# Two pairs of a chunk get their low part from an adding DMA, and one pair fewer is multiplied in full fp32

## The edit

The kinds become `DPDWPDWA` and `PDWADPWP`: per chunk there are 5 P, 5 D, 2 A and 4 W pairs in layers 1 and 2, where there were 6 P, 5 D and 5 W. For an A pair ScalarE writes the high part and, in a second pass, the negated high part into the buffer of the low part; a DMA issued by GpSimd then adds the product to it in SBUF (512 KB). The orders of making and using are new, also in the first chunk, which had an order of its own. The ring of P shrinks from 3 to 2, A gets one of 2. The weights of the top layers are no longer loaded after the second chunk's feed but near the end, into tiles of the embeddings that are free by then, and the rounding of `wt2` comes later.

```diff
-KIND = {1: "PDWPPDWP", 2: "DPDWPWDW"}
+KIND = {1: "DPDWPDWA", 2: "PDWADPWP"}
-TAIL = [5, 6, 7]
+TAIL = [5, 7, 6]
-MADE = {1: list(range(PAIRS)), 2: [g for g in range(PAIRS) if g not in TAIL]}
-USE = {1: [2, 0, 1, 6, 3, 4, 5, 7], 2: [0, 1, 2, 3, 4]}
-TAIL_USE = [5, 7, 6]
-FIRST_MADE = [0, 3, 2, 1, 4, 6, 7, 5]
-FIRST_USE = [2, 0, 3, 6, 1, 4, 5, 7]
+MADE = {1: [0, 1, 7, 3, 2, 4, 6, 5], 2: [1, 0, 3, 4, 2]}
+USE = {1: [0, 3, 1, 6, 2, 4, 7, 5], 2: [1, 2, 0, 4, 3]}
+TAIL_USE = [5, 6, 7]
-RING = {"W": 4, "P": 3, "D": 2}
+RING = {"W": 4, "P": 2, "D": 2, "A": 2}
...
 # sync: the loads of the top layers
-            top = [(wt1_sb[:, :, :], ...), (wt1d_sb[:, :], ...), (dense_sb[:, :], ...), (bt1_sb[:, :], bt1),
-                   (wt2_sb[:, :, :], ...), (bt2_sb[:, :], bt2), (wt3_sb[:, :], wt3)]
-            for dst, src in top:
-                sp.dma_start(dst, src).then_inc(top_loaded, 16)
+            for dst, src in ((bt1_sb, bt1), (bt2_sb, bt2), (wt3_sb, wt3)):
+                sp.dma_start(dst[:, :], src).then_inc(top_loaded, 16)
...
+            tiles_free(CHUNKS - 2, 2)
+            sp.dma_start(dense_sb, ...).then_inc(top_loaded, 16)
+            sp.dma_start(wt1d_sb, ...).then_inc(top_loaded, 16)
+            sp.dma_start(wt1_sb, ...).then_inc(top_loaded, 16)
+            tiles_free(CHUNKS - 1, 4)
+            sp.dma_start(wt2_sb, ...).then_inc(wt2_loaded, 16)
...
 # gpsimd
+            def add_product(k):
+                pool.wait_ge(high_negated, 1)
+                pool.sem_inc(high_negated, -1)
+                pool.dma_start(alow[k][:, :, :], afull[:, k, :, :], accum_op=ALU.add
+                               ).then_inc(low_added[k], 16)
...
-                take_low(1, c, s, 0)
-                take_low(1, c, s, 3)
-                gather_two(half, early)
-                take_low(1, c, s, 4)
-                take_low(1, c, s, 7)
-                gather_two(half + early, half - early)
+                gather_two(half, 3)
+                take_low(1, c, s, 1)
+                add_product(slot(1, c, s, 7))
+                gather_two(half + 3, 1)
...
+                take_low(1, c, s, 4)
+                gather_three(0, 2)
+                if not starts_at_zero(c):
+                    take_low(2, c - 1, s - 1, 5)
+                    take_low(2, c - 1, s - 1, 7)
...
-                gather_three(0, 3)
-                take_low(2, c, s, 1)
-                gather_three(3, 1)
-                take_low(2, c, s, 4)
+                take_low(2, c, s, 0)
+                add_product(slot(2, c, s, 3))
+                gather_three(2, 2)
...
 # scalar
+            def split_off(layer, c, s, g):
+                n, k = number(layer, c, g), slot(layer, c, s, g)
+                act.wait_ge(made["A"], n + 1)
+                wait(act, used["A"], n - ARING + 1)
+                nc.scalar.copy(ahigh[k][:, :, :], afull[:, k, :, :])
+                nc.scalar.activation(alow[k][:, :, :], afull[:, k, :, :], ACT.Copy, scale=-1.0
+                                     ).then_inc(high_negated, 1)
...
 # vector, in a chunk
-                order, n = (FIRST_MADE, 6) if first else (MADE[1], 4)
-                layer1(c, s, turn, order[:n])
-                take_low(1, c, s, 1)
-                layer1(c, s, turn, order[n:])
-                take_low(1, c, s, 5)
+                layer1(c, s, turn, [0, 1, 7])
+                take_low(1, c, s, 0)
+                layer1(c, s, turn, [3, 2, 4, 6])
+                take_low(1, c, s, 2)
+                if not first:
+                    pool_kept01(c - 1, b)
+                layer1(c, s, turn, [5])
...
+                make(2, c, s, 1)
                 make(2, c, s, 0)
-                take_low(2, c, s, 0)
-                make(2, c, s, 2)
-                make(2, c, s, 3)
-                make(2, c, s, 4)
-                take_low(2, c, s, 2)
+                make(2, c, s, 3)
+                take_low(2, c, s, 1)
+                make(2, c, s, 4)
+                if not (isinstance(c, int) and c < 2):
+                    pool_kept2(c - 2, a)
+                make(2, c, s, 2)
+                take_low(2, c, s, 4)
...
 # tensor
-                        pe.wait_ge(low[kind], n + 1)
+                        if kind == "A":
+                            pe.wait_ge(low_added[k], 16 * (c + 1))
+                        else:
+                            pe.wait_ge(low[kind], n + 1)
```

More of the change, by code:

```diff
@@ L48 @@
 LOADED = 16
-TOP_LOADS = 7
-KIND = {1: "PDWPPDWP", 2: "DPDWPWDW"}
-ORDER = {n: {k: [g for g in range(PAIRS) if KIND[n][g] == k] for k in "WPD"} for n in (1, 2)}
+TOP_LOADS = 6
+KIND = {1: "DPDWPDWA", 2: "PDWADPWP"}
+ORDER = {n: {k: [g for g in range(PAIRS) if KIND[n][g] == k] for k in "WPDA"} for n in (1, 2)}
 SPLIT = {n: [g for g in range(PAIRS) if KIND[n][g] != "W"] for n in (1, 2)}
-TAIL = [5, 6, 7]
-MADE = {1: list(range(PAIRS)), 2: [g for g in range(PAIRS) if g not in TAIL]}
-USE = {1: [2, 0, 1, 6, 3, 4, 5, 7], 2: [0, 1, 2, 3, 4]}
-TAIL_USE = [5, 7, 6]
-FIRST_MADE = [0, 3, 2, 1, 4, 6, 7, 5]
-FIRST_USE = [2, 0, 3, 6, 1, 4, 5, 7]
+TAIL = [5, 7, 6]
+MADE = {1: [0, 1, 7, 3, 2, 4, 6, 5], 2: [1, 0, 3, 4, 2]}
+USE = {1: [0, 3, 1, 6, 2, 4, 7, 5], 2: [1, 2, 0, 4, 3]}
+TAIL_USE = [5, 6, 7]
 WARM_UP, KEEP_WARM = 4, 3
 L0_PAIRS = 2
-RING = {"W": 4, "P": 3, "D": 2}
-WRING, PRING, DRING = (RING[k] for k in "WPD")
+RING = {"W": 4, "P": 2, "D": 2, "A": 2}
+WRING, PRING, DRING, ARING = (RING[k] for k in "WPDA")
 UNROLL = 4
@@ L78 @@
         + [(0, g) for g in range(L0_PAIRS) if k == "W"]
-        + [(2, g) for g in MADE[2] if KIND[2][g] == k] for k in "WPD"}
+        + [(2, g) for g in MADE[2] if KIND[2][g] == k] for k in "WPDA"}
 assert all(len(TURN[k]) * UNROLL % RING[k] == 0 for k in "WPD")
+assert len(TURN["A"]) == ARING and not any(KIND[2][g] == "A" for g in TAIL)
 assert all([g for g in MADE[n] if KIND[n][g] == k] == [g for g in USE[n] if KIND[n][g] == k]
[L82 to L85, removed]
+           for n in (1, 2) for k in "WPDA")
 def shift(k, q):
@@ L182, in dlrm_tower @@
         whole = [sb(f"whole{s}", [128, PAIR, COLS]) for s in range(WRING)]
-        pfull = sb("pfull", [128, PRING, PAIR, COLS])
+        full = sb("full", [128, PRING + ARING, PAIR, COLS])
+        pfull, afull = full[:, 0:PRING, :, :], full[:, PRING:PRING + ARING, :, :]
         phigh = [sb(f"phigh{s}", [128, PAIR, COLS], fp32r) for s in range(PRING)]
         plow = [sb(f"plow{s}", [128, PAIR, COLS], fp32r) for s in range(PRING)]
+        ahigh = [sb(f"ahigh{s}", [128, PAIR, COLS], fp32r) for s in range(ARING)]
+        alow = [sb(f"alow{s}", [128, PAIR, COLS], fp32r) for s in range(ARING)]
         dhigh = [sb(f"dhigh{s}", [128, PAIR, COLS], fp32r) for s in range(DRING)]
@@ L205, in dlrm_tower @@
         bias = [sb(f"bias{n}_sb", [128, 1]) for n in range(3)]
-        wt1_sb = sb("wt1_sb", [128, 2, HID1])
-        wt1d_sb = sb("wt1d_sb", [PARTS * DENSE, HID1])
-        dense_sb = sb("dense_sb", [PARTS * DENSE, BATCH])
         bt1_sb = sb("bt1_sb", [128, HID1 // 128])
-        wt2_sb = sb("wt2_sb", [128, HID1 // 128, HID2])
         bt2_sb = sb("bt2_sb", [128, HID2 // 128])
         wt3_sb = sb("wt3_sb", [128, HID2 // 128])
-        parts = [nc.alloc_sbuf_tensor_at(f"parts{s}", [128, n, COLS], fp32r, offset=xsh_at[s])
-                 for s, n in enumerate((15, 4))]
+        PARTS_AT = (5, 0)
@@ L217, in spare @@
+        parts = [nc.alloc_sbuf_tensor_at(f"parts{s}", [128, n, COLS], fp32r,
+                                         offset=xsh_at[s] + PARTS_AT[s] * COLS * 4)
+                 for s, n in enumerate((11, 8))]
         def spare(s, first, tiles):
-            return parts[s][:, first:first + tiles, :]
-        wt1_high, wt1_low = spare(0, 0, 2), spare(0, 2, 2)
-        wt2_high, wt2_low = (spare(0, t, 2).rearrange("p t (v j) -> p (t v) j", v=2)
+            return parts[s][:, first - PARTS_AT[s]:first - PARTS_AT[s] + tiles, :]
@@ new lines, in dlrm_tower @@
+        wt1_sb = xsh[0][:, 0:2, :]
+        wt1d_sb = xsh[0][0:PARTS * DENSE, 2, :]
+        dense_sb = xsh[0][0:PARTS * DENSE, 3:5, :].rearrange("p t n -> p (t n)")
+        wt2_sb = xsh[1][:, 8:10, :].rearrange("p t (v j) -> p (t v) j", v=2)
+        dense_parts = spare(0, 5, 2).rearrange("p t n -> p (t n)")[0:PARTS * DENSE, :]
+        wt1d_parts = spare(0, 7, 1)[0:PARTS * DENSE, 0, :]
+        wt1_high, wt1_low = spare(0, 8, 2), spare(0, 10, 2)
+        wt2_high, wt2_low = (spare(1, t, 2).rearrange("p t (v j) -> p (t v) j", v=2)
@@ L222, in dlrm_tower @@
                              for t in (4, 6))
-        dense_parts = spare(0, 8, 2).rearrange("p t n -> p (t n)")[0:PARTS * DENSE, :]
-        wt1d_parts = spare(0, 10, 1)[0:PARTS * DENSE, 0, :]
-        pool_high, pool_low = ([spare(0, t, 2), spare(1, t - 11, 2)] for t in (11, 13))
+        pool_high, pool_low = ([spare(0, t, 2), spare(1, t - 12, 2)] for t in (12, 14))
         hid2 = xsh[1][:, 12:12 + 2 * BLOCKS2, :].rearrange("p (m h) n -> p m (h n)", h=2)
```

(127 more changed lines are left out.)

## The computation

```python
e = jnp.stack([tbl_f[ids[:, f]] for f in range(32)], axis=1)      # 1024 x 32 x 16, gathered
x0 = h = e
for i in range(3):                                                # W0, W1, W2 with 128 maps each
    z = (x0[:, :, None, :] * h[:, None, :, :]).reshape(B, F * G, E)
    y = relu(einsum('oc,bce->boe', W[i], z) + b[i][None, :, None])
    x_keep, h = (y[:, :half], y[:, half:]) if i != 2 else (y, y)
    xs.append(x_keep)
z = jnp.sum(jnp.concatenate(xs, axis=1), axis=2)                  # 1024 x 256
h = maximum(concatenate([z, dense_ctx], axis=1) @ W_top1 + b_top1, 0.0)
h = maximum(h @ W_top2 + b_top2, 0.0)
y = h @ W_top3                                                    # 1024 x 1
```

## The kernel as it stood

| | before |
|---|---|
| measured time, median of 3 | 954.16 us (953.93 to 955.13) |
| the profiled execution: its time, its span | 954.04 us, 952.2 us |
| TensorE busy | 925.1 us (97%) |
| VectorE busy | 894.2 us (94%), 826 instructions |
| ScalarE busy | 587.8 us (62%) |
| GpSimd busy | 746.6 us (78%) |
| from 80 to 800 us, in 120 us | TensorE 120.00, VectorE about 119, ScalarE about 77, GpSimd about 101 |
| chain that ended last | TensorE 94% |
| low part on GpSimd (L431) | 192 of 2392 ns |
| products on VectorE (L716 and L732) | 192 + 160 + 160 + 64, 1212 to 1225 ns each |
| low part on VectorE (L725) | 160 of 1218 ns |
| rounding on ScalarE (L548) | 192 of 1048 ns, 160 of 1014 ns |
| load of a quarter of a chunk's tiles, 1024 KB | 127 times, 6.5 us from issue to landing |

### Profiler output for the unedited kernel

How to read it: one execution, slowest core, us unless ns; L and a number is a source line. 1 busy time by engine, 2 the same in 40 slices (tenths; PEclk the granted TensorE clock), 3 DMA queues, 4 the chain that set the end, 5 groups by cost and what they waited for, 6 DMA issues and landing times.

```text
span 952.2 us, 12000 instructions
## 1 busy us (share of the span) xinstructions
PE 925.1 (97%) x3166; PEld 596.0 (63%) x3166; DVE 894.2 (94%) x826; ACT 587.8 (62%) x708; POOL 746.6 (78%) x514
## 2 busy tenths in 40 slices
PE   2889999999999999999999999999999999999999
PEld 1456666666666666666666666666666666666665
DVE  1799999999999999999999999999999999999981
ACT  2466666656666666666665666666566666666654
POOL 6888888888888889888889888888888888865520
PEclk9999999999999999999999999999999999999999
DMA  6845543454455345445534543554445345434000
GB/s 205 324 153 191 195 170 136 181 190 148 158 195 184 132 171 189 156 146 195 192 132 163 189 178 129 191 195 145 151 185 192 126 178 195 169 136 174 1 1 0
DMA packets 44846, 153.37 MB, mean 161 GB/s; under 512 B 10039, under 2 KB 23095, under 8 KB 28568
## 3 DMA queue, kind: packets, MB, share of 16 engines
q1 hardware_dynamic: 34600, 147.97, 41.5%
q0 software_dynamic: 8192, 2.11, 2.8%
q10 hardware_dynamic: 2032, 3.02, 0.9%
HBM read 148.87 MB, written 4.20 MB: 161 GB/s over the span
## 4 chain that ended last, share of the span: by engine, by line
PE 94%; POOL 2%; DMA 1%; DVE 1%; issue 1%; ACT 0%; SPq 0%; ACTq 0%; POOLq 0%
PE banks L860 79%; PE banks L870 11%; POOL gathered L420 1%; PE banks L947 1%; PE banks L884 1%; DMA xsh<-x_scratch 1%; PE banks L876 1%; DVE pfull L716 0%; PE banks L955 0%; PE banks L886 0%; POOL plow L431 0%; DMA base_sb<-in_field_base 0%; DMA gathered<-in_tables,rows_now 0%; DVE whole L716 0%; DMA x_scratch<-gathered 0%
## 5 line engine op out<-in xcount | busy, mean ns | idle before, releaser
L431 POOL TENSOR_TENSOR plow<-pfull,phigh 128x1024 fp32r<-128x1024 f32 x192 | 456.2, 2392 | 99.3 <-ACT phigh L548 98.4
L860 PE MATMUL banks<-whole,w_whole 128*128 128x512 f32 x640 | 296.4, 594 | 2.5 <-DVE whole L716 2.5
L420 POOL DMA_INDIRECT gathered<-in_tables,rows_now x256 | 244.9, 957 | 67.7 <-issue 58.4
L548 ACT CAST phigh<-pfull 128x1024 fp32r<-128x1024 f32 x192 | 201.2, 1048 | 95.9 <-DVE pfull L716 94.1
L548 ACT CAST dhigh<-banks 128x1024 fp32r<-128x1024 f32 x160 | 162.3, 1014 | 144.2 <-DVE banks L716 143.3
L716 DVE TENSOR_TENSOR pfull<-xsh,banks 128x1024 f32<-128x1024 f32 x192 | 232.6, 1212 | 0.6 <-DVE w_low L815 0.6
L716 DVE TENSOR_TENSOR banks<-xsh,banks 128x1024 f32<-128x1024 f32 x160 | 195.9, 1225 | 10.4 <-ACT banks L525 9.2
L725 DVE TENSOR_TENSOR dlow<-banks,dhigh 128x1024 fp32r<-128x1024 f32 x160 | 194.8, 1218 | 1.1 <-ACT dhigh L548 1.1
L716 DVE TENSOR_TENSOR whole<-xsh,banks 128x1024 f32<-128x1024 f32 x160 | 194.0, 1213 | 0.0
L860 PE MATMUL banks<-phigh,w_high 128*128 128x512 f32 x384 | 191.1, 498 | 1.3 <-POOL plow L431 1.3
L860 PEld LDWEIGHTS banks<-whole,w_whole 128*128 128x128 f32 x640 | 121.0, 189 | 106.7 <-issue 95.3
(11 more groups left out here) (60 smaller groups left out, 590.2 us busy)
## 6 DMA issues: line engine op xcount, KB each, us to landing
xsh<-x_scratch SPq DMA_DIRECT2D x127, 1024.0 KB, 6.5
xall<-x_scratch SPq DMA_DIRECT2D x31, 256.0 KB, 3.0
gathered<-in_tables,rows_now POOLq DMA_INDIRECT x256, 3.4
x_scratch<-gathered SPq DMA_DIRECT2D x126, 32.0 KB, 1.5
xsh<-x_scratch SPq DMA_DIRECT2D x2, 512.0 KB, 5.6
wt_sb<-in_wt SPq DMA_DIRECT2D x2, 512.0 KB
pfull<-in_w_split ACTq DMA_DIRECT2D x1, 768.0 KB, 4.8
pfull<-in_w_split ACTq DMA_DIRECT2D x1, 640.0 KB, 5.9
```

Of the source, the lines that this page charges most:

```text
L420: pool.indirect_dma_start(out=gathered[s][:, n * EMBED:(n + 1) * EMBED], out_offset=None, in_=tables, in_offset=bass.IndirectOffsetOnAxis( ...
L431: nc.gpsimd.tensor_tensor(plow[k][:, :, :], pfull[:, k, :, :], phigh[k][:, :, :], ALU.subtract).then_inc(low["P"], 1)
L548: nc.scalar.copy((phigh if kind == "P" else dhigh)[k][:, :, :], full).then_inc(high[kind], 1)
L860: last = nc.tensor.matmul(y, w, z, start=start and m == 0, stop=stop and m == len(terms) - 1)
```

## Timing with the edit

The edit cost 13.8% of the run time.

The kernel with the change takes 1083.87 us (median of 4, 1082.22 to 1092.08) against 954.33 us (median of 4, 953.93 to 955.13) before: a ratio of 1.1377, 95% interval 1.1349 to 1.1405. The profiled execution took 1082.22 us, its span is 1080.4 us, and the mean granted clock of TensorE is 0.956, where it was 0.998.

The account below looks back on a forecast made before the run. TensorE and VectorE were taken to bound the steady chunks almost equally; 954.2 us, less 9.5 for the steady chunks, plus 3, gave about 948 us, with 8 in 10 between 942 and 960.

Parts of the forecast that it names:

- the adding DMA has slack in the steady state: Steady chunks: the A pairs are made third and used next to last or last, the DMA engines about half busy.
- The rival: Every chunk: adding DMA or ScalarE's longer queue delays a low part or hidden map by 0.5 us; about 962 us; slower 0.2.
- The gain of 9.5 us: Steady chunks: about 0.3 us less in each, 9 to 10 us in all, entered in the sum as 9.5 us.
- 0.33 us per chunk off TensorE: Steady chunks: one whole pair becomes a split one, 0.33 us less for TensorE per chunk, 32 times 0.33 = 10.6 us.
- floor of VectorE at 27.2 us: Steady chunks: VectorE keeps 18 products and 5 subtractions, with 2 reductions, so a chunk takes at least 27.2 us.
- I had counted 0.3: Steady chunks: about 0.3 of the 0.4 us above VectorE's floor can go in each chunk.
- The head and the end: First chunk: VectorE waits early for tiles, 1 to 3 us lost, partly given back; end: later wt2 split, up to 1 us.
- three more passes per chunk: ScalarE, each chunk: three more passes of about 1.05 us, from 64% to about 75% busy; hidden maps perhaps a little later.

## Looking back

### Why the prediction of a gain was wrong

**Outright.** The change lost 130 us because layer 2's adding DMA lands too late for a loop that it has become a part of. The forecast was 948 us (942 to 960) with a 0.7 chance of faster; the kernel took 1083.87 us. With both adding DMAs left out and everything else of the change kept it took 953.84 us, as before (ratio 1.0001, 0.9991 to 1.0011); with only layer 2's left out 958.95 us; with only layer 1's left out 1090.37 us.

**The step that failed: "the adding DMA has slack in the steady state".** It rested on the pair being made third and used last, and on the DMA engines being half busy. Neither is a length of time. The loop, read from the changed kernel's trace between 514 and 535 us, is: layer 1's sum, 1.43 us to the hidden maps of layer 2, 6.14 us of products, rounding, negation and one subtraction until the DMA is issued, the DMA, then 13.5 us of TensorE for that pair and the next chunk's layer 1, whose sum starts the loop again. Without the DMA that is 21.1 us, so in a chunk of 27.45 us, as it is without the additions, the DMA may take 27.45 - 21.1 = 6.3 us. It took 7.6, 10.0 and 8.0 us in three chunks in a row. All terms but the DMA's own could have been estimated from rows of before, and for the DMA the 6.5 us of a 1 MB load beside others was a warning.

**Why the DMA is that long.** Three parts, each shown by one run that changed it. The tile loads: they are issued 0.2 us after it; in the changed kernel layer 1's DMA, which meets almost none of them, lands in 4.7 us and layer 2's in 9.7 (medians), and with tile loads of a quarter of the size the kernel took 961.07 us with both additions in it. Layer 2's DMA then still took 6.1 us, and where the 1.4 us over layer 1's come from stays open. The addition: as a plain copy of the same 512 KB the kernel took 974.85 us; an addition keeps all 16 DMA engines for 2.7 us, a copy for 1.6 us. The place: with the pair made and issued first the DMA's packets were through before the loads began in 24 of the 25 chunks between 80 and 800 us, and TensorE's wait for it fell from 91.6 to 2.0 us (1010.3 us in all, as ScalarE's two passes then held up the D pair by about 1.5 us in a chunk).

The Trainium skill, "DMA: Bandwidth & Descriptors", section "Anatomy of one DMA — SWDGE (gpsimd) path", fits a DMA issued by GpSimd as 2.0 us and the bytes at 436 GB/s; for 512 KB that makes an estimate of 3.2 us. The trace roughly agrees for the copy where few loads run beside it (layer 1's: 2.9 us at least, 3.0 the median) and not for the addition (4.6 us at least). The same page of the Trainium skill, section "Queues, rings and completion order", says that each DMA engine goes round the queues that have work for it, packet by packet. The landing of 9.7 us beside the loads and 4.7 us without them agrees.

**The sum of the loss.** TensorE waited 91.6 us for the low part. Its busy time is 958.5 us against 921.9 us without the DMAs, 36.6 us more for the same matmuls: after a wait of 3.52 us they started 0.43 us apart (the 1.2 GHz level) from 545.2 to about 548.7 us, and from 80 to 1020 us the mean granted clock was 0.96. 91.6 + 36.6 = 128.2 us of the 129.0 between the two spans (1080.4 and 951.4 us). The loop gives the same per chunk: the adding DMA is 27% of the chain, 292 us or 9.4 us in each of 31 chunks; 21.1 + 9.4 + 1.1 for the clock (36.6 / 32) = 31.6 us, and a chunk took 31.56.

**The rival was named with the right mechanism and the wrong size.** I wrote that the DMA, queued beside the 1 MB loads and the gathers, or ScalarE's longer queue might delay a low part or a hidden map by 0.5 us in every chunk, 962 us. The DMA did. It was 3.95 us per chunk (31.56 against 27.61), eight times that: in a loop the whole excess over 6.3 us comes back each time, and the clock adds to it.

**The gain of 9.5 us was not there either.** The forecast took 0.33 us per chunk off TensorE, down to a floor of VectorE at 27.2 us. Without the additions the chain passed from TensorE to VectorE, and a chunk took 27.45 us. The term mis-sized is the floor: two times in a chunk a D product has to wait for the D subtraction that reads the same PSUM banks, which adds 0.12 us each. That leaves 27.61 - 27.45 = 0.16 us per chunk, about 5 us, where I had counted 0.3.

**The head and the end** were forecast as a loss of 1 to 3 and up to 1 us. Without the additions they were 1.9 and 1.3 us, which takes back most of those 5 us. With the additions the first three chunks lost 15 us.

**ScalarE** did get three more passes per chunk and held nothing up by itself: without the additions it was busy for 90 of 120 us, as forecast. Beside the DMA its passes for the A pair are a part of the 6.14 us of the loop.

### What to carry to other kernels

Before a DMA replaces work of an engine, draw the loop of waits that it joins and count what the loop leaves for it in microseconds; "made early, used late" and "half busy" say nothing about that. Then look at what is issued at the same moment on the same DMA engines, and take the landing under that load, not the one in an empty stretch. When two engines are full to within 2%, relief for one is worth at most the distance to the other, so count the other's operations start to start, its waits for shared PSUM banks included.

### What the runs showed of the hardware that was not expected

- An SBUF to SBUF DMA of 512 KB that adds lands in 4.6 us at best and one that copies in 2.9 us, with the same number of packets. GpSimd needs 0.97 us to issue the first and 0.58 us for the second.
- Beside 1 MB loads the adding DMA's landing doubles (9.7 against 4.7 us, medians of layers 2 and 1 in the changed kernel; layer 2's took 6.1 us with loads of a quarter of that), although the DMA engines were busy for only 60% of the time from 80 to 1020 us.
- With waits of 1.2 to 5.9 us on TensorE, one in nearly every chunk, its mean granted clock was 0.956; the same kernel without the DMAs, and so without these waits, had 0.996.
